# Weights kept as bf16 copies in HBM, and zeros only for empty rows, in an attention and mixture-of-experts layer

## The diff under test

Bf16 copies of weights, zeros by index.

In pass 1 SyncE stores the even blocks of Wk and Wq, and blocks 1 to 7 of Wv, from their buffers to HBM as bf16; in pass 2 it stores the odd blocks of Wk and Wq. A buffer is loaded again only when its store is done. Even blocks of Wk and Wq in pass 2, all of them in passes 3 and 4, and blocks 1 to 7 of Wv from pass 2 on are loaded from these copies. In passes 3 and 4 GpSimd's queue also copies 37 FFN blocks from HBM to HBM with conversion, and eight more during the second FFN stage's loads, five blocks of each of the nine experts; the FFN loads those 45 from the copies (the shared expert's five twice). The 40 stores of zeros are gone. In the first FFN stage VectorE works out the row numbers of the empty rows of each expert, with row numbers that lie past the bound for the others, and GpSimd scatters zeros to them in 40 indirect DMAs. The register reads that TensorE made in one piece after the hidden part of the first FFN stage are spread over that stage's down projection.

```diff
             YN[_b, _t, _d] = _y
 NRING = 18
+
+CASTS = [(_e, _j) for _e in (8, 0, 1, 2, 3, 4, 5, 6, 7) for _j in (3, 8, 13, 18, 23)]
+CAST_OF = {_ej: _n for _n, _ej in enumerate(CASTS)}
+LATE_CASTS = 8
+CAST_AT = {_g: (5 if _g in (48, 64) else 1) for _g in range(48, 77)}
 
 NACC = 10
...
         self.xs = dint("xs", [SLOTS, D], BF16)
         self.eo = dint("eo", [SLOTS, D], BF16)
+        self.wb = dint("wb", [len(CASTS), 128, D + 64], BF16)
+        self.wkb = dint("wkb", [H, 128, D], BF16)
+        self.wqb = dint("wqb", [H, 128, D], BF16)
+        self.wvb = dint("wvb", [8, 128, 16 * 256], BF16)
 
         at = lambda n, s, dt, o: nc.alloc_sbuf_tensor_at(n, s, dt, offset=SB0 + o)
...
@@ -688,15 +705,17 @@
             if b == 0:
 
                 t.wait_ge(self.v_flag, 1)
-                count = [t.value_load(self.rows[0:1, e:e + 1]) for e in range(NX)]
+                count, self.cols = [], []
                 one = t.to_reg(1)
-                self.cols = [t.shape_register(e) for e in range(NX)]
-                for e in range(NX):
-                    width = t.value_load(self.wide[0:1, e:e + 1], min_val=NARROW, max_val=CAP - 256)
-                    t.move_shape([self.cols[e]], [[(one, width), (one, one), (one, one), (one, one)]])
             if b < NX:
                 self.pe_xg(t, b)
-            self.pe_down(t, b)
+            for tt in range(4 if 0 < b < NB - 1 else 8):
+                self.pe_down(t, b, tt)
+                if b == 0:
+                    count.append(t.value_load(self.rows[0:1, tt:tt + 1]))
+                    width = t.value_load(self.wide[0:1, tt:tt + 1], min_val=NARROW, max_val=CAP - 256)
+                    self.cols.append(t.shape_register(tt))
+                    t.move_shape([self.cols[tt]], [[(one, width), (one, one), (one, one), (one, one)]])
...
@@ -913,9 +931,7 @@
         a.activation(self.mv2[:, 3:4], self.mv2[:, 2:3], AF.Exp, scale=-0.5).then_inc(self.a_rs2, 1)
 
     def act_x2(self, a, n):
-        if n == 0:
-            a.wait_ge(self.d_zero, 16 * (SLOTS // 128))
-        else:
+        if n:
             a.wait_ge(self.d_x2, 16 * n)
             a.wait_ge(self.t_gate, n)
...
+    def dve_empty(self, v):
+
+        v.wait_ge(self.d_sc[2], 32 * 5)
+        v.memset(self.xn2[2][:, :], 0.0).then_inc(self.v_zero, 1)
+        v.wait_ge(self.p_iota, 4)
+        cb = self.cnt[:, :]
+        cnt = bass.AP(tensor=cb.tensor, offset=cb.offset, ap=[list(cb.ap[0]), [1, NX], [0, 5]])
+        v.tensor_tensor(self.zrow[:, :, :], self.zbase[:, :, :], cnt, OP.add).then_inc(self.v_tmp, 1)
+        self.nv_tmp += 1
+        v.wait_ge(self.v_tmp, self.nv_tmp)
+        v.tensor_tensor(self.zend[:, :, :], self.zrow[:, :, :], self.zend[:, :, :],
+                        OP.is_ge).then_inc(self.v_tmp, 1)
+        self.nv_tmp += 1
+        v.wait_ge(self.v_tmp, self.nv_tmp)
+        v.scalar_tensor_tensor(self.zidx[:, :, :], self.zend[:, :, :], FAR, self.zrow[:, :, :], OP.mult,
+                               OP.add).then_inc(self.v_zero, 1)
+
...
@@ -1389,7 +1422,6 @@
         self.dve_gates(v, 0)
         self.dve_chain(v, 0)
         self.dve_G(v, 0)
-        v.memset(self.x2T[:, :], 0.0).then_inc(self.v_cst, 1)
...
@@ -1471,6 +1503,8 @@
                         self.dve_lg(v, 14 + ic)
                     for step in LATE[ic]:
                         self.dve_left(v, 4, step)
+                if b == 0 and ic == 4:
+                    self.dve_empty(v)
                 if b == NB - 1:
                     for T in MIXES[ic]:
...
+    def stored(self, i):
+
+        if i < 16:
+            return 0 if i % 2 else 32 * (i // 2 + 1)
+        return 32 * ((i - 17) // 2 + 1) if i < 32 and i % 2 else 0
+
     def pool_wk(self, p, i):
 
         if i >= 2:
             p.wait_ge(self.t_k, 2 * (i - 2) + 2 if i - 2 < 16 else i - 2 + 17)
-        p.dma_start(self.wk[i % 2][:, :], self.wk_t[i % 16, :, :]).then_inc(self.d_wk[i % 2], 16)
+            if self.stored(i - 2):
+                p.wait_ge(self.d_back[i % 2], self.stored(i - 2))
+        src = self.wkb if i >= 32 or i >= 16 and i % 2 == 0 else self.wk_t
+        p.dma_start(self.wk[i % 2][:, :], src[i % 16, :, :]).then_inc(self.d_wk[i % 2], 16)
 
     def pool_wq(self, p, i):
         if i >= 2:
             p.wait_ge(self.t_q, i - 1)
-        p.dma_start(self.wq[i % 2][:, :], self.wq_t[i % 16, :, :]).then_inc(self.d_wq[i % 2], 16)
+            if self.stored(i - 2):
+                p.wait_ge(self.d_back[i % 2], self.stored(i - 2))
+        src = self.wqb if i >= 32 or i >= 16 and i % 2 == 0 else self.wq_t
+        p.dma_start(self.wq[i % 2][:, :], src[i % 16, :, :]).then_inc(self.d_wq[i % 2], 16)
 
     def pool_wv(self, p, i, n):
 
         if i:
             p.wait_ge(self.t_v, 2 * (n + 1))
+        if 2 <= i < 9:
+            p.wait_ge(self.d_wvb, 16 * (i - 1))
+        src = self.wvb if i > 8 and i % 8 else self.wv_t
         for hf in range(2):
             p.dma_start(self.wv[:, 2048 * hf:2048 * (hf + 1)],
-                        self.wv_t[i % 8, :, 2048 * hf:2048 * (hf + 1)]).then_inc(self.d_wv[hf], 16)
+                        src[i % 8, :, 2048 * hf:2048 * (hf + 1)]).then_inc(self.d_wv[hf], 16)
 
     def pool_wv_next(self, p, u):
...
     def pool_scatter(self, p, n):
         p.wait_ge(self.v_idx, n + 1)
         p.wait_ge(self.v_xn2, n + 1)
-        if n == 0:
-            p.wait_ge(self.d_zero, 16 * (SLOTS // 128))
         for c in range(2):
             p.indirect_dma_start(self.xs[:, :],
                                  bass.IndirectOffsetOnAxis(self.idx[:, n, c:c + 1].bitcast(U32), 0),
                                  self.xn2[n % 3][:, :], None, bounds_check=self.limit,
                                  oob_is_err=False).then_inc(self.d_sc[n % 3], 16)
+
+    def pool_empty(self, p, e):
+        if e == 0:
+            p.wait_ge(self.v_zero, 2)
+        for j in range(5):
+            p.indirect_dma_start(self.xs[:, :],
+                                 bass.IndirectOffsetOnAxis(self.zidx[:, e, j:j + 1].bitcast(U32), 0),
+                                 self.xn2[2][:, :], None, bounds_check=self.limit,
+                                 oob_is_err=False).then_inc(self.d_zero[min(e, 1)], 16)
 
     def pool_gather(self, p, T):
         if T < 3:
@@ -1592,6 +1648,17 @@
             p.indirect_dma_start(self.gg[T % 3][c][:, :], None, self.eo[:, :],
                                  bass.IndirectOffsetOnAxis(self.idx[:, T, c:c + 1].bitcast(U32), 0),
                                  bounds_check=self.limit, oob_is_err=False).then_inc(self.d_gg[T % 3], 16)
+
+    def ffn_weight(self, e, j):
+        if j >= 16:
+            return self.w2_t[e, j - 16, :, :]
+        return (self.w3_t if j % 2 else self.w1_t)[e, j // 2, :, :]
+
+    def pool_cast(self, p, n):
+
+        late = n >= len(CASTS) - LATE_CASTS
+        p.dma_start(self.wb[n, :, 0:D], self.ffn_weight(*CASTS[n])).then_inc(
+            self.d_cast_late if late else self.d_cast, 16)
 
     def pool_chunk(self, p, c):
...
@@ -1619,7 +1686,14 @@
                 p.wait_ge(self.t_u3, HN[o, i // 2, len(BLOCKS[o][2]) - 1])
             else:
                 p.wait_ge(self.t_y, YN[o, BLOCKS[o][1] - 1, 3])
-        src = self.w2_t[e, j - 16, :, :] if j >= 16 else (self.w3_t if j % 2 else self.w1_t)[e, j // 2, :, :]
+        src = self.ffn_weight(e, j)
+        n = CAST_OF.get((e, j))
+        if n is not None:
+            src = self.wb[n, :, 0:D]
+            if n >= len(CASTS) - LATE_CASTS:
+                p.wait_ge(self.d_cast_late, 16 * LATE_CASTS)
+            else:
+                p.wait_ge(self.d_cast, 16 * (len(CASTS) - LATE_CASTS))
         p.dma_start(self.wr[c % NRING][:, :], src).then_inc(self.d_wr[c % NRING], 16)
 
...
@@ -1636,11 +1710,16 @@
         self.pool_wk(p, 0)
         self.pool_wq(p, 0)
         self.pool_wk(p, 1)
+        p.iota(self.zbase[:, :, :], [[CAP, NX], [128, 5]], channel_multiplier=1,
+               allow_small_or_imprecise_dtypes=True).then_inc(self.p_iota, 1)
+        p.iota(self.zend[:, :, :], [[CAP, NX], [0, 5]], base=CAP, channel_multiplier=0,
+               allow_small_or_imprecise_dtypes=True).then_inc(self.p_iota, 1)
         p.dma_start(self.nw[:, :], self.nw_t[:, :]).then_inc(self.d_cst, 16)
         p.dma_start(self.gw[:, :], self.gw_t[:, :]).then_inc(self.d_cst, 16)
         self.pool_wv(p, 1, 1)
         self.pool_wq(p, 1)
...
@@ -1649,6 +1728,9 @@
             if g + 1 < NG and QH[g + 1][0] and w_index(g + 1) + 2 < 64:
                 self.pool_wk(p, w_index(g + 1) + 2)
                 self.pool_wq(p, w_index(g + 1) + 2)
+            for _ in range(CAST_AT.get(g, 0)):
+                self.pool_cast(p, ncast)
+                ncast += 1
             if q == 1 and h < 15:
                 if h == 0:
                     p.wait_ge(self.t_ln, 14)
...
@@ -1682,6 +1764,11 @@
                 self.pool_scatter(p, 14)
             if c == 24:
                 self.pool_scatter(p, 15)
+            if 35 <= c < 35 + LATE_CASTS:
```

(71 more changed lines are left out.)

## The program it belongs to

```python
x = x + attention(layernorm(x))      # x [4, 4096, 2048] f32
x = x + ffn(layernorm(x))

def attention(x):                    # 16 heads of 128, gated linear attention
    q = silu(x @ Wq.T)
    log_f = log_sigmoid(sigmoid(x @ Wk.T))
    v = x @ Wv.T
    o = chunked_gla(q, v, log_f)     # decay per channel, k = 1 - exp(log_f)
    return rmsnorm(o, norm_w) @ Wo.T

def ffn(x):                          # 8 experts, 2 per token, and a shared one
    scores = softmax(x @ gate_w.T)
    weights, idx = top_k(scores, 2)
    h = einsum('td,eid->eti', x, w1)
    g = silu(h) * einsum('td,eid->eti', x, w3)
    y = sum over the two chosen e of weight * (g @ w2[e].T)
    z = silu(x @ ws1.T) * (x @ ws3.T) @ ws2.T
    return y + z
```

## Where the time went without the edit

| what | value |
|---|---|
| time, median | 2380.76 us |
| profiled execution, its own time | 2378.34 us |
| its span, slowest core (core 4) | 2376.8 us |
| spans of all cores | 2349.0 to 2376.8 us |
| TensorE matmul busy | 2206.8 us (93%) |
| VectorE, ScalarE, GpSimd busy | 45%, 29%, 14% |
| queue with conversion (q0) over the whole span | 76640 packets, 278.47 MB, 68.8% of 16 engines |
| queue without (q1) over the whole span | 33840 packets, 163.59 MB, 19.6% |

### Profiler output for the unedited kernel

The page is one execution under the profiler, slowest core; times in us unless marked ns, Lnnn a source line. Parts: engine busy times, 40 slices in busy tenths (PEclk is TensorE's granted clock), DMA queues, the critical chain, the costliest instruction groups (busy, mean ns, idle before and its releaser), DMA issues.

```text
span 2376.8 us, 43960 instructions; the slowest of 8 cores (2349.0 to 2376.8 us)
## 1 busy us (share of the span) xinstructions
PE 2206.8 (93%) x15525; PEld 1399.9 (59%) x15688; DVE 1065.4 (45%) x2176; ACT 693.1 (29%) x1342; POOL 331.3 (14%) x539
## 2 busy tenths in 40 slices
PE   5998988999999999999999899989979999998977
PEld 4665664566646665556444467857756697683433
DVE  5676756666666665566441221121111211211366
ACT  4443542355515552445221102121111211111000
POOL 1110100112101210121111010111101021011230
PEclk9999999999999999999999999999989999999988
DMA  7999967699839895798799489899999899999998
GB/s 121 200 206 211 192 124 160 196 174 155 148 142 205 154 149 134 191 181 154 143 243 236 122 234 174 162 189 188 234 192 192 156 189 213 188 206 189 235 308 300
DMA packets 110701, 444.99 MB, mean 187 GB/s; under 512 B 12416, under 2 KB 12432, under 8 KB 100368
## 3 DMA queue, kind: packets, MB, share of 16 engines
q0 software_dynamic: 76640, 278.47, 68.8%
q1 hardware_dynamic: 33840, 163.59, 19.6%
HBM read 577.84 MB, written 109.05 MB: 289 GB/s over the span
## 4 chain that ended last, share of the span: by engine, by line
PE 66%; DMA 20%; DVE 7%; issue 4%; ACT 1%; another core or an unknown queue 1%; POOL 0%; DVEq 0%; SPq 0%; ACTq 0%; POOLq 0%
PE ps L781 14%; PE ps L737 11%; PE ps L450 10%; PE ps L463 8%; DMA wr<-w_t 7%; PE ps L748 7%; PE ps L424 6%; PE ps L435 6%; DMA wv<-wv_t 3%; DMA out<-acc 2%; DVE FW L1135 2%; DMA eo<-eos 2%; DMA out<-y 1%; DVE Tt L1188 1%; DMA gg<-eo,idx 1%
## 5 line engine op out<-in xcount | busy, mean ns | idle before, releaser
L781 PE MATMUL ps<-wr,gb 128*128 128x512 bf16 x1124 | 254.2, 386 | 36.9 <-DMA wr<-w_t 35.3
L450 PE MATMUL ps<-wv,xT 128*128 128x256 bf16 x2048 | 246.7, 281 | 29.3 <-DMA wv<-wv_t 19.8
L1623 POOL DMA_DIRECT2D wr<-w_t x240 | 128.3, 548 | 874.6 <-PE ps L748 356.4
L737 PE MATMUL ps<-xg,wr 128*128 128x256 bf16 x2048 | 246.2, 274 | 3.3 <-ACT eos L1095 3.2
L748 PE MATMUL ps<-xg,wr 128*128 128x0 bf16 x2048 | 246.1, 274 | 0.0
L463 PE MATMUL ps<-wo,ob 128*128 128x512 bf16 x996 | 230.5, 386 | 16.1 <-DVE y L1315 11.7
L1075 ACT ACTIVATE sil<-ps 128x256 bf16<-128x256 f32 (+2 forms) x160 | 74.6, 470 | 569.6 <-PE ps L737 426.9
L435 PE MATMUL ps<-xT,wq 128*128 128x512 bf16 x978 | 231.9, 379 | 7.1 <-DVE qt L1200 3.7
L450 PEld LDWEIGHTS ps<-wv,xT 128*128 128x128 bf16 x2048 | 202.2, 101 | 61.5 <-issue 33.2
L424 PE MATMUL ps<-xT,wk 128*128 128x512 bf16 x983 | 224.9, 381 | 4.9 <-DMA wk<-wk_t 2.4
L1465 DVE TENSOR_TENSOR gb<-sil,ps 128x256 bf16<-128x256 bf16 (+1 forms) x128 | 62.4, 488 | 367.1 <-PE ps L737 284.4
(11 more groups left out here) (163 smaller groups left out, 2551.5 us busy)
## 6 DMA issues: line engine op xcount, KB each, us to landing
wr<-w_t POOLq DMA_DIRECT2D x240, 512.0 KB, 32.4
wv<-wv_t POOLq DMA_DIRECT2D x64, 512.0 KB, 7.2
wk<-wk_t POOLq DMA_DIRECT2D x64, 512.0 KB, 12.1
wq<-wq_t POOLq DMA_DIRECT2D x64, 512.0 KB, 10.7
xs<-x2T SPq DMA_DIRECT2D x40, 512.0 KB, 16.0
y1d<-y SPq DMA_DIRECT2D x20, 1024.0 KB, 6.5
xst<-xs SPq DMA_DIRECT2D x40, 512.0 KB, 20.4
eo<-eos SPq DMA_DIRECT2D x40, 512.0 KB, 9.8
```

The lines of the kernel that those rows point to most:

```text
L450: ins = t.matmul(self.ps[:, b, (i % 2) * 256:(i % 2 + 1) * 256], self.x_of(q)[:, k, i * 128:(i + 1) * 128], self.wv[:, k * 256:(k + 1) * 2 ...
L737: ins = t.matmul(self.ps[:, bk, 0:w], self.wr[c % NRING][:, k * 128:(k + 1) * 128], rhs, start=(k == 0), stop=(k == 15))
L781: ins = t.matmul(self.ps[:, bk, :], lhs, self.wr[c % NRING][:, dg * 512:(dg + 1) * 512], start=(ic == 0), stop=(ic == 7))
L1623: p.dma_start(self.wr[c % NRING][:, :], src).then_inc(self.d_wr[c % NRING], 16)
```

## On the chip

Run time went down by 1.4%.

The changed kernel takes 2348.57 us (median) against 2381.06 us of the kernel before in the same comparison: a ratio of 0.9858 with a 95% interval of 0.983 to 0.9886, about 33 us won. The profiled execution took 2342.07 us; the cores' spans are 2311.5 to 2340.5 us, the slowest is now core 3.

A forecast was written before the change was run, and what follows sets the result against it. TensorE, nearly always busy, was taken to lose time to weight loads, with DMA engines full in stretches of the experts. Terms: 28 + 14 + 6 + 8 - 6 = 50 us won, so 2330 us, range 2298 to 2366.

The forecast's parts named there:

- FFN loads: Expert FFN stages: bf16 blocks save about 7 us per stage; some 28 us of waits and 14 us of clock go.
- The packet prices: DMA engine time per packet: 0.363 us in casting queue q0, 0.188 us in q1; a bf16 block saves 1.4 us.
- Register reads: Before the first transposes: the 6.5 us of reads in one piece hide behind the down projection, 6 us won.
- Zeros against weight stores in attention: Passes 0 and 1: forty zero stores give way to some thirty weight stores; 8 of 19.8 us Wv wait go.
- bf16 loads in passes 2 to 4: Passes 3 and 4: loading saved about equals what the casts add, and they were short of nothing: 0 us.
- Late casts: First two expert stages: eight casts, with the zeros' indirect DMAs, hold GpSimd's queue and starve them; no term in the sum.
- the way to end slower: First two expert stages starve, casts delay Wk in passes 3 and 4: 70 us lost, 40 won, 2410 us; slower 0.04.
- Late zeros: First expert: its rows are read only after scattered zeros issued deep in the shared FFN; 6 us charged.

## Review

### Why the prediction was right in its range and too high in its gain

The forecast was 2330 us (2298 to 2366), 50 us less than before; the kernel takes 2348.57 us, 32.5 us less, a ratio of 0.9858. The main cause of the outcome, in means over the cores: the change won about 67 us, 26 of them in the attention, where the forty stores of zeros left passes 0 and 1, and 39 in the expert stages and the end that read copied blocks, and gave 34 back around the first expert. There eight casts stand ahead of the weight loads (28 us), and 40 scatters of zeros take TensorE time from one die. The range held partly by luck: 18 us too little for the attention stand against 28 us for the eight casts that the sum left out. As built, with eight late casts, the FFN's copies win little that is clear of the noise: without any of them the kernel took 2355.9 us, a ratio of 0.9917 (0.9869 to 0.9966), where the changed kernel's interval is 0.983 to 0.9886.

- **FFN loads, forecast 42 us (waits and clock): right in mechanism and about right in size.** The packet prices of 0.363 and 0.188 us said 7 us a stage; from expert 2 on to the end the changed kernel is 19.7 + 2.7 + 16.2 = 38.6 us faster. A kernel with the attention copies and no FFN copies lacks 32.7 us of this: it needs 297.7 us for experts 2 to 4 and 334.5 us for the end, where 37 copies give 279.6 and 324.7 us and the 45 of the changed kernel 280.5 and 320.5 us. The price of a bf16 load, read from another queue, held in the casting queue itself: 0.184 us a packet for the attention's copies. Part of the end's gain lies in a gap that the forecast did not list, ahead of the last down projection: 2.2 to 15.1 us before, 1.9 to 5.6 us after, 3.0 to 9.8 us without FFN copies. The view names no releaser for it.
- **Register reads, forecast 6 us: right.** The shared FFN's hidden part went from 119.0 us on all cores to 112.3 us on every core that the scatters left alone.
- **Zeros against weight stores in attention, forecast 8 us: the term was nearly three times too small.** The step that failed took the difference of two counts of stores (forty against some thirty) as the gain. With the zeros by index and no weight stores TensorE reaches pass 1's output projection at 354.8 us, 28.0 us earlier than before, and its waits for Wv up to there fall from 20.9 to 2.9 us; the rest is clock, granted 0.982 where it was 0.955. With the weight stores too it gets there at 360.7 us, so that the thirty stores cost 5.9 us; in the changed kernel at 362.1 us, 20.7 us earlier than before. With both kinds of stores, seventy, it gets there at 409.6 us, with 41.1 us of waits for Wv. Whether thirty weight stores cost so little because each follows its own load while five zeros came at once, or because thirty just fit, was not tried.
- **bf16 loads in passes 2 to 4, forecast 0: too small by some 5 to 8 us.** The step said that these passes were short of nothing. From pass 1's output projection to the FFN the kernel before needs 836.0 us, with 4.4 us of waits for Wk and Wv; without any copy it is 836.5 us, with the attention copies alone 829.0 us and no such wait, in the changed kernel 830.8 us. This pays back the weight stores: the FFN starts at 1191.4 us without stores and copies of the attention's weights and at 1189.7 us with them, and at 1192.9 us in the changed kernel, 25.9 us earlier than before.
- **Late casts: left out of the sum, named only as the way to end slower.** This is the step that cost most. The forecast's own packet price would have told it: 8 x 128 x 0.363 / 16 = 23.2 us of every engine, and 25.5 us at the 0.398 us measured there, ahead of blocks that the first expert needs at once. The wait is 22 to 30 us on all cores, and the stretch from expert 0's down projection through expert 1's hidden part costs 28.0 us more than before (117.7 us). With no late cast it takes 89.8 us again, with sixteen 141.9 us. With the zeros stored as before, so that nothing else disturbs, taking the eight out gives 25.4 us in that stretch and 12.9 us of the whole (2357.25 for 2370.13 us); 7.4 us of the difference are paid in the end, which then reads eight blocks from f32. The Trainium skill, "DMA: Bandwidth & Descriptors", section "Two DMAs through the same engine are not ordered", says that within one queue of one engine descriptors start in order. The trace fits this: the loads issued from 1300 to 1400 us, among the casts, land after a median of 45.2 us, and in the same window and core without late casts after 30.3 us.
- **Late zeros, forecast a charge of 6 us for a late read of the first expert's rows: wrong in mechanism, too small in size.** TensorE had no wait for these rows. It had gaps with no semaphore while GpSimd sent the 40 scatters, with the granted clock down to 0.66 in one such stretch, on the cores of one die. From the start of the FFN through expert 0's hidden part that die needed 247.5 us in the changed kernel, against 234.6 on the other; without late casts one die needed 261.9 and the other 229.1 us. With the zeros stored as before all cores need 224.2 to 233.0 us. This is also why leaving out the late casts alone showed no gain in time (2346.84 us): one die ended at 2278 to 2296 us, but the other at up to 2344 us sets the time.

Shown: that the gaps come with the scatters. In the traces of all five kernels that scatter zeros the four cores of one die have 5 to 25 us of gaps over 0.4 us from 1255 to 1345 us and the other die has none; the three kernels that store zeros have none on any core, whether VectorE works out the row numbers or not (the kernel before has the one piece of register reads there, 6.6 us on every core). The two that store zeros beside weight copies ran on another chip than four of the five; that this is not the chip's doing rests on the kernel before: its trace has no such gaps, and on the chip of those four its dies ended 11 us apart (medians 2355.7 and 2366.3 us), where the kernel without late casts had 40 us between them (2289.9 and 2330.4 us). Open: why on one die only (the first in the changed kernel's trace, the second in the four others), and which feature of the scatters does it. By their construction most of their row numbers lie past the bound; a kernel with only the rows that exist was not tried.

### What to carry to other kernels

Price a copy that is made to save loads at the place where it runs: here 37 copies in passes 3 and 4 cost about 1.5 us (830.5 us from pass 1's output projection to the FFN, 829.0 us without them), and eight ahead of an expert's loads cost 28 us in that stretch, so the sum needs a line for them. Work that is moved out of a full stretch brings what its stretch lost by it, here 28 us where the difference in traffic had suggested 8. Two effects of a change can cancel in a sum, as the weight stores and the bf16 loads did at the FFN's start; part the span where the one ends and the other begins. And look at every core of every die: when two causes sit on different cores, taking away one of them shows in the stages long before it shows in the time.

### What the runs showed of the hardware that was not expected

- While GpSimd sent 40 indirect DMAs (0.97 us each), TensorE on the cores of one die had gaps that no semaphore in the profile ends, up to 2.7 us on core 4, and the DMA share of that core fell to 0.54 in the same 45 us; the other die ran at clock 1.00 without such gaps. With plain stores of the zeros there was no such stretch on any of the eight cores.
- With eight HBM-to-HBM casts in the queue a packet took 0.398 us (core 3, 1400 to 1480 us), against 0.363 us for the FFN's loads with conversion before.
- Thirty stores of weights in passes 0 and 1 raised the DMA share from 0.79 to 0.96 (core 0, 120 to 300 us, zeros not stored in either) and cost 5.9 us up to pass 1's output projection; forty stores of zeros had cost 28.0 us there.
